# Attention and mixture-of-experts layer on one core: the first copies split in two, a constant moved to GpSimd, VectorE's and TensorE's order changed in a few steps

## The chip, the core and the metric

The kernel runs on one core of a Trainium2 chip. The metric is the device time in microseconds (us) of one execution; the kernel before took 376.66 us (median of three runs, 376.23 to 376.83). One further execution was recorded by the hardware profiler; all rows below come from it. Engines are named as the profile names them: PE is TensorE, PEld its weight loads, DVE VectorE, ACT ScalarE, POOL GpSimd, SP SyncE; SPq and ACTq are the queues from which SP and ACT issue transfers.

## The reference, cut to what matters

Four sequences of 512 tokens of width 128 go through one layer. All tensors are float32.

```python
h = layernorm(x)                                   # (x - mean) / sqrt(var + 1e-5), over 128
q, k, v = h @ Q_w[i] + Q_b[i], ...                 # 16 heads of width 64
p = softmax(where(causal, -1e5, q @ k.T / 8))      # 512 x 512 per head and sequence
x = x + sum_i (p @ v) @ O_w[i] + O_b
h = layernorm(x)
g = top-2 of softmax(h @ router_w.T), renormalised # 8 experts
u = h @ up_proj[e]                                 # 128 -> 256
x = x + sum_e g[e] * (silu(u[:128]) * u[128:]) @ down_proj[e]
```

## The kernel before

All products are made of float16 halves: a float32 value is split into a high half (rounded to float16) and a low half (what is left), and a product is three matmuls: high by high, high by low, low by high (lines 1226 to 1228). High halves are mostly written by ACT, low halves by DVE or POOL. Everything in SBUF is cut from one tensor, `arena`, so every row names it; PSUM has eight banks.

Attention runs in 32 steps, one pair of heads of one sequence each; `s` is a step, and `n0` to `n5` are the first six, whose order is written out by hand in the functions `first_steps` of each engine. From step 6 on `step(s)` issues work of several steps at once: the projections of `s`, the row maxima of `s - 2`, the exponentials of `s - 4`, probabilities times values of `s - 5`, the transposes of the result of `s - 6`. A step goes like this:

- PE projects queries and keys (`project`), ACT and DVE write their halves into the buffer `halves` (`halves_high`, line 799; `halves_low`, line 1055).
- Transfers copy `halves` into one of four slots of `stack` (`copies`, lines 375 and 376; slot 0's copies of one head are issued from ACT in `first_copies`, lines 640 and 641). A slot has four kinds: KLO and KHI (low and high half of the keys), QHL (low half of the queries, with the high half in the other 64 partitions) and QSH. `constants` (line 380) fill the other partitions of KLO and QSH once for each slot. `dup_done` counts the copies that have landed.
- PE makes the scores with queries on partitions from KHI and QHL alone (`scores_n`, line 1412), DVE their row maxima (`maxima`, line 1044), PE transposes those (`max_rows`, line 1362), ACT writes them down (`max_row`, line 716), and a small transfer puts them into the stack (`row`).
- PE makes the transposed scores from all four kinds (`scores_t`, lines 1395 to 1399), ACT the exponentials (`expo`, line 746) and their high halves (`high`, line 753), POOL the low halves (`low`, line 543; POOL also makes one high half, line 535). In the last four steps, which the code calls `shared`, DVE makes two of five low halves (line 1009). PE multiplies with the values (`attend`, lines 1428 to 1430). In these last steps DVE also splits the weights of the later stages (`later_low`, line 985) and adds the output bias to the residual (line 1001), both called from `fill`.
- DVE divides (`An`), PE transposes (line 1465), ACT and DVE write the halves of the attention's output (lines 785 and 1098), and `project_out` multiplies by the output weights.

Each engine works through its own list in order; semaphores alone tie the engines together. Matmuls on `identb` at line 1240 (`warm`) fill PE's time in the first microseconds. `statistics` makes mean and variance of a sequence on DVE, the last of its nine instructions adds 1e-5 (line 886); for sequences 1 to 3 POOL takes the inverse root (line 478) and normalises.

Behind attention come the second normalisation, the router and the experts, with 32 units (expert, sequence) in a pipeline of their own.

## Time and profile before

| | before |
|---|---|
| median of three runs | 376.66 us |
| the profiled execution | 375.7 us |
| its span, first to last instruction | 373.7 us |
| PE busy | 353.9 us (95%) |
| DVE busy | 315.5 us (84%) |
| ACT busy | 304.2 us (81%) |
| POOL busy | 276.8 us (74%) |
| granted TensorE clock, mean | 0.998 of full |

Busy shares are means over stages. Which engine sets the pace is read stage by stage: an engine whose row has no idle time in a stage sets it there; where every engine has some, the chain of waits has to be followed.

### The profile page before, as it was taken

To read this page: it belongs to the slowest core of one execution; us is meant where nothing else is said; L and a number is where in the kernel's file an instruction comes from. 1 tells how busy PE (TensorE), PEld (TensorE's weight loads), DVE (VectorE), ACT (ScalarE), POOL (GpSimd) and SP (SyncE) were. 2 spreads that over 40 slices of the span, in tenths; PEclk is the share of its full clock that TensorE was granted. 3 is DMA by queue.
4 is the path that set the end of the run, shared out by engine and by line. 5 is a ranking of instruction groups with operands and counts; after the bars stand their busy time and mean duration, and the time that the engine had idled before them with its cause. 6 is when DMAs were issued, how large, how long until landed. Compare 5 with 4: busy or idle time off the path is not lost. (4 is left out here: it accounts for less than half of the span.)

```text
span 373.7 us, 13269 instructions
## 1 busy us (share of the span) xinstructions
PE 353.9 (95%) x4933; PEld 266.9 (71%) x4933; DVE 315.5 (84%) x1184; ACT 304.2 (81%) x615; POOL 276.8 (74%) x269
## 2 busy tenths in 40 slices
PE   6577999999999999999999999999899999999994
PEld 2244677887787887787887777887699986666663
DVE  4589899999899999899999899998997578778567
ACT  3669799988999988899998999989993639988881
POOL 7625877788977788987778877787683127898893
PEclk9999999999999999999999999999999999999999
DMA  6987466443545443455776455445300000011011
GB/s 155 198 167 161 104 142 152 88 88 87 108 105 124 94 89 86 102 106 122 168 189 143 105 117 122 88 87 103 108 2 4 2 2 0 4 30 30 1 31 29
DMA packets 42800, 34.03 MB, mean 91 GB/s; under 512 B 9296, under 2 KB 42224, under 8 KB 42736
## 3 DMA queue, kind: packets, MB, share of 16 engines
q1 hardware_dynamic: 42272, 32.79, 39.5%
q8 instruction: 39, 0.64, 0.7%
q10 hardware_dynamic: 464, 0.40, 0.4%
q14 instruction: 25, 0.20, 0.2%
HBM read 5.85 MB, written 1.05 MB: 18 GB/s over the span
## 5 line engine op out<-in xcount | busy, mean ns | idle before, releaser
L543 POOL TENSOR_TENSOR arena<-arena 128x512 f16<-128x512 f32 x152 | 178.4, 1184 | 51.0 <-ACT arena L753 48.6
L1044 DVE CUSTOM_DVE_ANT_0 arena<-bank,arena 128x128 bf16<-128x128 f32 (+3 forms) x256 | 117.3, 486 | 3.6 <-issue 3.1
L1226 PE MATMUL bank<-arena 128*128 128x128 f16 (+2 forms) x526 | 115.5, 256 | 4.5 <-POOL arena L508 1.6
L1227 PE MATMUL bank<-arena 128*128 128x128 f16 (+2 forms) x526 | 117.0, 256 | 0.0
L1228 PE MATMUL bank<-arena 128*128 128x128 f16 (+2 forms) x526 | 115.6, 256 | 0.0
L746 ACT ACTIVATE arena<-bank 128x512 f32<-128x512 f32 x160 | 95.7, 599 | 19.6 <-PE bank L1399 19.0
L753 ACT ACTIVATE arena<-arena 128x512 f16<-128x512 f32 x128 | 82.2, 642 | 0.9 <-ACT arena L716 0.8
L1395 PE MATMUL bank<-arena 128*128 128x128 f16 (+3 forms) x256 | 76.1, 299 | 0.8 <-ACT arena L746 0.8
L1428 PE MATMUL bank<-arena 128*128 128x65 f16 x640 | 64.5, 194 | 0.9 <-issue 0.9
L1412 PE MATMUL bank<-arena 128*128 128x128 f16 (+3 forms) x256 | 60.6, 299 | 4.2 <-DMA arena<-arena 2.6
L1429 PE MATMUL bank<-arena 128*128 128x64 f16 x640 | 64.5, 193 | 0.0
L1430 PE MATMUL bank<-arena 128*128 128x65 f16 x640 | 64.3, 193 | 0.0
L1226 PEld LDWEIGHTS bank<-arena 128*128 128x128 f16 x526 | 51.1, 98 | 18.2 <-DVE arena L1055 2.7
L1228 PEld LDWEIGHTS bank<-arena 128*128 128x128 f16 x526 | 51.1, 98 | 15.0
L1055 DVE SCALAR_TENSOR_TENSOR arena<-bank,arena 128x512 f16<-128x512 f32 x64 | 47.7, 748 | 15.9 <-ACT arena L799 15.9
L1428 PEld LDWEIGHTS bank<-arena 128*128 128x128 f16 x640 | 58.7, 97 | 1.4 <-issue 1.0
L1429 PEld LDWEIGHTS bank<-arena 128*128 128x128 f16 x640 | 58.6, 98 | 0.3
L1430 PEld LDWEIGHTS bank<-arena 128*128 128x128 f16 x640 | 58.7, 97 | 0.0
L1227 PEld LDWEIGHTS bank<-arena 128*128 128x128 f16 x526 | 51.1, 98 | 9.5
L1396 PE MATMUL bank<-arena 128*128 128x128 f16 x256 | 55.9, 218 | 0.0
L1399 PE MATMUL bank<-arena 65*128 65x384 f16 (+1 forms) x192 | 52.8, 275 | 0.0
L799 ACT ACTIVATE arena<-bank,arena 128x512 f16<-128x512 f32 x64 | 43.6, 686 | 9.0 <-PE bank L1228 8.1
(111 smaller groups left out, 665.3 us busy)
## 6 DMA issues: line engine op xcount, KB each, us to landing
arena<-arena SPq DMA_DIRECT2D x63, 256.0 KB, 3.5
arena<-arena SPq DMA_DIRECT2D x71, 128.0 KB, 3.6
arena<-in_L_attn_x_dram SPq DMA_DIRECT2D x4, 256.0 KB, 3.7
arena<-in_L_ffn_up_proj_dram SPq DMA_DIRECT2D x2, 512.0 KB, 4.8
out_dram<-arena SPq DMA_DIRECT2D x8, 128.0 KB, 1.9
arena<-in_L_attn_O_w_dram SPq DMA_DIRECT2D x1, 512.0 KB, 4.7
arena<-in_L_ffn_down_proj_dram SPq DMA_DIRECT2D x1, 512.0 KB, 4.9
arena<-arena SPq DMA_DIRECT2D x29, 2.0 KB
```

Source lines behind the costliest of these rows:

```text
L543: g.tensor_tensor(Pl[:, n[1] % 2, u, :], P32[:, (5 * n[1] + u) % 4, :], Ph[:, n[1] % 2, u, :], ALU.subtract).then_inc(pl_done, 1)
L746: a.activation(P32[:, idx % 4, :], st_b[idx % 2][:, :], ACT.Exp, scale=1.0 / SC).then_inc(exp_done, 1)
L753: a.activation(Ph[:, m[1] % 2, u, :], P32[:, idx % 4, :], ACT.Identity).then_inc(pha_done, 1)
L1044: v.tensor_tensor_reduce(junk[:, idx % 2, first:first + n], sn_b[idx % 2][:, first:first + n], mask[:, S - n:S], -1.0 / SC, 3e38, ALU.add, ...
L1226: pe.matmul(dst, ah, bh, start=first, stop=False)
L1227: pe.matmul(dst, ah, bl, start=False, stop=False)
L1228: return pe.matmul(dst, al, bh, start=False, stop=last)
L1395: pe.matmul(dst, st[:, KHI, keys], st[:, QHL, rows], start=True, stop=False)
L1412: mm = pe.matmul(sn_b[idx % 2][:, first:first + P * (i + 1)], st[:, QHL, P * i:P * i + P], st[:, KHI, 0:P * (i + 1)], start=True, stop=True)
L1428: pe.matmul(dst, ph, vh, start=(j == 0), stop=False)
L1429: pe.matmul(dst[:, 0:DH], ph, vl, start=False, stop=False)
L1430: mm = pe.matmul(dst, pl, vh, start=False, stop=(j == i))
```

## The change

Four things are changed.

1. The copies of the first step. Before, one head's four kinds go from SP and the other's from ACT, both once all four halves are written. Now each queue first sends KHI and QHL, once the two high halves and the first low half are written, and then, as a transfer of its own with the new semaphore `rest_in`, KLO and QSH. The constants of slot 0 follow on SP. Who overwrites the buffer (ACT and DVE in step `n2`) and who reads KLO and QSH (PE's first `scores_t`) waits for `rest_in` too.
2. The addition of 1e-5 in the first normalisation of sequences 1 to 3 goes from DVE to POOL, ahead of the inverse root; the constant is a small tile, `eps`, that DVE writes first.
3. In the first steps PE transposes the maxima of `n0` before it makes the first scores of `n1`, and DVE writes the low half of sequence 1's input (`x_low(1)`) before two other pieces.
4. In the last attention steps DVE makes maxima ahead of low halves; `later_low(0)` waits for POOL's last low half of the step before it, and `later_low(1)` comes a step later.

SP's list at the start; line 375 copies four kinds, 376 the other partitions' two, 380 the constants (line 388 is the new second part, 377 and 378 the copies of later steps). Before:

```order
L375 DMA arena<-arena 64x4x512 [waits lo_done]
L376 DMA arena<-arena 64x2x512
L380 DMA arena<-arena 64x2x512 [waits const_done]
L380 DMA arena<-arena 64x2x512
L375 DMA arena<-arena 64x4x512 [waits lo_done]
L376 DMA arena<-arena 64x2x512
```

And now:

```order
L385 DMA arena<-arena 64x2x512 [waits lo_done,hi_done]
L386 DMA arena<-arena 64x2x512
L388 DMA arena<-arena 64x2x512 [waits lo_done]
L392 DMA arena<-arena 64x2x512 [waits const_done]
L392 DMA arena<-arena 64x2x512
L377 DMA arena<-arena 64x4x512 [waits lo_done]
L378 DMA arena<-arena 64x2x512
```

The first transfer has half its size and an earlier condition, and one transfer more stands ahead of the constants.

PE's list around the first transposes of maxima (1362 before, 1393 now; 1412 and 1445 are `scores_n`, 1233 and 1264 the transposes of sequence 1's input). Before:

```order
L1233 MATMUL bank<-arena 128x128 [waits xn_done]
L1233 MATMUL bank<-arena 128x128 x3
L1412 MATMUL bank<-arena 128x512 [waits max_done,dup_done1]
L1362 MATMUL bank<-arena 8x128 [waits max_done]
L1226 MATMUL bank<-arena 128x512 [waits lo_done,vl_done]
```

And now:

```order
L1264 MATMUL bank<-arena 128x128 [waits xn_done]
L1264 MATMUL bank<-arena 128x128 x3
L1393 MATMUL bank<-arena 8x128 [waits max_done]
L1445 MATMUL bank<-arena 128x512 [waits max_done,dup_done1]
L1257 MATMUL bank<-arena 128x512 [waits lo_done,vl_done]
```

The scores, which wait for the second step's copies (`dup_done1`), now stand behind the transpose.

DVE's list in the third and fourth step from the end of attention (1009 is the low half, 985 `later_low`, 1001 the bias, 1098 the output's low half; now 1038, 1012, 1030 and 1129). Before:

```order
L1009 TENSOR_TENSOR arena<-arena 128x512 [waits phd_done]
L985 SCALAR_TENSOR_TENSOR arena<-arena 128x1024 [waits w2h_done] x2
L1098 SCALAR_TENSOR_TENSOR arena<-bank,arena 128x512 [waits ath_done]
L1009 TENSOR_TENSOR arena<-arena 128x512 [waits pha_done]
L1066 RECIPROCAL arena<-bank 128x4 [waits norm_done,av_mm]
L1066 RECIPROCAL arena<-bank 128x4
L1071 TENSOR_TENSOR arena<-bank,arena 128x4x64 [waits rec_done,at_mm]
L1071 TENSOR_TENSOR arena<-bank,arena 128x4x64 [waits rec_done]
```

And now:

```order
L1038 TENSOR_TENSOR arena<-arena 128x512 [waits phd_done]
L1012 SCALAR_TENSOR_TENSOR arena<-arena 128x1024 [waits w2h_done,pl_done]
L1129 SCALAR_TENSOR_TENSOR arena<-bank,arena 128x512 [waits ath_done]
L1038 TENSOR_TENSOR arena<-arena 128x512 [waits pha_done]
L1097 RECIPROCAL arena<-bank 128x4 [waits norm_done,av_mm]
L1097 RECIPROCAL arena<-bank 128x4
L1102 TENSOR_TENSOR arena<-bank,arena 128x4x64 [waits rec_done,at_mm]
L1102 TENSOR_TENSOR arena<-bank,arena 128x4x64 [waits rec_done]
L1038 TENSOR_TENSOR arena<-arena 128x512 [waits phd_done]
L1012 SCALAR_TENSOR_TENSOR arena<-arena 128x1024 [waits w2h_done]
L1030 TENSOR_TENSOR arena<-arena 128x2048 [waits x2_in]
```

One of the two splits has a further wait (`pl_done`), the other stands a step later, ahead of the bias.

The diff, cut to what the text speaks of:

```diff
@@ SP: first_steps calls first_copies() instead of copies(n0) @@
+            def first_copies():
+                own, h = slice(0, DH), 0
+                sp.wait_ge(hi_done, 2)
+                sp.wait_ge(lo_done, 1)
+                sp.dma_start(stack[0:DH, 0, 1:3, h, :], halves[own, 0, 1:3, :]).then_inc(dup_done[0], 16)
+                sp.dma_start(stack[DH:P, 0, 1:3, h, :], halves[own, 0, 1:4:2, :]).then_inc(dup_done[0], 16)
+                sp.wait_ge(lo_done, 2)
+                sp.dma_start(stack[0:DH, 0, 0:4:3, h, :], halves[own, 0, 0:4:3, :]).then_inc(rest_in, 16)
@@ POOL: normalise @@
-                    pool.wait_ge(stat_done, 9 * (b + 1))
+                    pool.wait_ge(stat_done, 9 + 8 * b)
+                    pool.wait_ge(eps_done, 1)
+                    g.tensor_tensor(rstd[:, tiles], mv[:, tiles, 1], eps, ALU.add).then_inc(var_done, 1)
+                    pool.wait_ge(var_done, b)
@@ ACT: first_copies @@
+                act.wait_ge(hi_done, 2)
+                act.wait_ge(lo_done, 1)
+                act.dma_start(stack[0:DH, 0, 1:3, h, :], halves[own, 0, 1:3, :]).then_inc(dup_done[0], 16)
+                act.dma_start(stack[DH:P, 0, 1:3, h, :], halves[own, 0, 1:4:2, :]).then_inc(dup_done[0], 16)
                 act.wait_ge(lo_done, 2)
-                act.dma_start(stack[0:DH, 0, :, h, :], halves[own, 0, :, :]).then_inc(dup_done[0], 16)
-                act.dma_start(stack[DH:P, 0, 1:3, h, :], halves[own, 0, 1:4:2, :]).then_inc(dup_done[0], 16)
+                act.dma_start(stack[0:DH, 0, 0:4:3, h, :], halves[own, 0, 0:4:3, :]).then_inc(rest_in, 16)
@@ ACT halves_high and DVE halves_low, i == 0 @@
+                    if number(s) == 2:
+                        act.wait_ge(rest_in, 32)
@@ DVE: first_steps @@
                 maxima(n1, 0)
+                x_low(1)
+                maxima(n1, 1)
                 values_low(n2)
-                maxima(n1, 1)
-                x_low(1)
@@ DVE: fill @@
                 if c == STEPS + 2:
+                    low_wait(dve, minus(s, EXP + 1), 4)
                     later_low(0)
+                if c == STEPS + 3:
                     later_low(1)
@@ DVE: step @@
+                if live(w):
+                    maxima(w, 0)
                 if live(n) and shared(n):
                     dve.wait_ge(phd_done, count(n, 1, 1))
                     low(n, 3)
                 fill(s)
-                if live(w):
-                    maxima(w, 0)
...
+                if live(w):
+                    maxima(w, 4)
                 if live(m) and shared(m):
                     low(m, 1)
-                if live(w):
-                    maxima(w, 4)
@@ PE: first_steps @@
+                max_rows(n0)
                 scores_n(n1, 0)
-                max_rows(n0)
@@ PE: scores_t @@
+                if number(m) == 0 and u == 0:
+                    pe.wait_ge(rest_in, 32)
```

## Rows read from the trace of the kernel before

**Rows 1.** By stretch: length, busy PE, PEld, DVE, ACT, POOL; clock, DMA share, GB/s.

```profile
16.00:40.00 24.00, 17.27 (x137) 9.84 (x138) 19.32 (x83) 17.22 (x33) 13.20 (x13) 1.00 0.83 175
40.00:260.00 220.00, 218.89 (x3362) 171.98 (x3360) 199.93 (x820) 197.98 (x388) 178.89 (x172) 1.00 0.50 112
260.00:275.00 15.00, 12.91 (x228) 10.65 (x226) 13.14 (x39) 14.23 (x27) 10.02 (x10) 1.00 0.29 78
275.00:320.00 45.00, 45.00 (x689) 38.28 (x687) 34.46 (x103) 27.24 (x56) 20.68 (x18) 1.00 0.01 2
320.00:374.00 54.00, 48.80 (x478) 31.68 (x476) 38.92 (x109) 39.72 (x98) 43.26 (x37) 0.98 0.07 21
```

**Rows 2.** PE in order of time, 15.3 to 18.6: start, duration, instruction, idle before.

```profile
15.31 0.59 PE L1240 MATMUL bank<-arena 128*128 128x512 bf16 x2
18.48 0.38 PE L1412 MATMUL bank<-arena 128*128 128x512 f16 x1 [2.57 <-DMA arena<-arena]
```

**Rows 3.** Lines 640 and 641: issue time, start, and time to landing.

```profile
L640 ACTq DMA_DIRECT2D arena<-arena x1: 744/744/744, 11.8 to 11.8; - x1
DMA to landing us min/median/max: 4.9/4.9/4.9
...
L641 ACTq DMA_DIRECT2D arena<-arena x1: 1269/1269/1269, 12.6 to 12.6; - x1
DMA to landing us min/median/max: 5.7/5.7/5.7
```

**Rows 4.** DVE in order of time, before the first copies.

```profile
10.40 1.41 DVE L1055 SCALAR_TENSOR_TENSOR arena<-bank,arena 128x512 f16<-128x512 f32 x2 [1.01 <-ACT arena L799]
```

**Rows 5.** ACT in order of time, 11.6 to 26.2.

```profile
11.67 0.59 ACT L723 ACTIVATE arena<-bank 128x512 f16<-128x512 f32 x1
...
20.43 0.69 ACT L799 ACTIVATE arena<-bank,arena 128x512 f16<-128x512 f32 x1
...
26.14 0.63 ACT L609 ACTIVATE arena<-arena 128x512 f16<-128x512 f32 x1 [1.37 <-issue]
```

**Rows 6.** PE in order of time, 22.9 to 24.3.

```profile
22.93 0.38 PE L1412 MATMUL bank<-arena 128*128 128x512 f16 x1
24.20 0.27 PE L1362 MATMUL bank<-arena 128*8 128x128 f32 x1 [0.89 <-DVE arena L1044]
```

**Rows 7.** Line 376, the copies of the second step, 16 to 20.

```profile
L376 SPq DMA_DIRECT2D arena<-arena x2: 626/627/628, 16.9 to 18.4; - x2
DMA to landing us min/median/max: 4.0/4.1/4.2
```

**Rows 8.** DVE in order of time, around 28.

```profile
28.11 0.75 DVE L1055 SCALAR_TENSOR_TENSOR arena<-bank,arena 128x512 f16<-128x512 f32 x1 [0.85 <-ACT arena L799]
```

**Rows 9.** Line 478, POOL's inverse root: shortest, median and longest.

```profile
L478 POOL TENSOR_TENSOR arena<-arena x3: 1007/1012/1041, 16.6 to 141.2; 128x4 f32<-128x4 f32 x3
```

**Rows 10.** PE in order of time, 261 to 274, the rows with a wait.

```profile
261.53 0.39 PE L1412 MATMUL bank<-arena 128*128 128x512 f16 x1 [0.25 <-DVE arena L1044]
...
266.62 0.27 PE L1362 MATMUL bank<-arena 128*8 128x128 f32 x1 [0.53 <-DVE arena L1044]
...
270.64 0.19 PE L1428 MATMUL bank<-arena 128*128 128x65 f16 x1 [0.91 <-issue]
...
273.81 0.34 PE L1395 MATMUL bank<-arena 128*128 128x384 f16 x1 [0.22 <-ACT arena L746]
```

**Rows 11.** DVE in order of time, 265 to 269.

```profile
265.18 0.68 DVE L1009 TENSOR_TENSOR arena<-arena 128x512 f16<-128x512 f32 x1
...
268.30 1.22 DVE L985 SCALAR_TENSOR_TENSOR arena<-arena 128x1024 f16<-128x1024 f32 x1
```

**Rows 12.** Line 543, POOL's low halves: 250 to 300, then 268.6 to 269.6 alone.

```profile
L543 POOL TENSOR_TENSOR arena<-arena x17: 1154/1162/2917, 249.1 to 283.6; 128x512 f16<-128x512 f32 x17
...
L543 POOL TENSOR_TENSOR arena<-arena x1: 1948/1948/1948, 268.6 to 268.6; 128x512 f16<-128x512 f32 x1
```

**Rows 13.** ACT in order of time, around 267.4.

```profile
267.39 0.60 ACT L746 ACTIVATE arena<-bank 128x512 f32<-128x512 f32 x1 [0.20 <-PE bank L1399]
```

More of the change, by code:

```diff
@@ L124, in build @@
         minus_half = f32(cut(QT), QT)
+        eps = f32(cut(QT), QT)
         an_at = cut(S)
@@ L216, in build @@
         part_done, add_done, half_done = sem("part_done"), sem("add_done"), sem("half_done")
-        table_done = sem("table_done")
+        table_done, eps_done = sem("table_done"), sem("eps_done")
+        rest_in, var_done = sem("rest_in"), sem("var_done")
         def count(n, per, plus):
@@ L372, in copies @@
                 wait(sp, st_mm, count(s, 5, -15))
-                for h in range(1 if number(s) == 0 else 2):
+                for h in range(2):
                     own = slice(DH * h, DH * h + DH)
@@ L390, in first_steps @@
             def first_steps(n0, n1, n2, n3, n4, n5):
-                copies(n0)
+                first_copies()
                 sp.wait_ge(const_done, 3)
@@ L878, in statistics, with aggregates, spread @@
                 spread(b, done)
-            def spread(b, done):
-                dve.wait_ge(done, 9 * b + QT)
+            def aggregates(b, done, first):
+                dve.wait_ge(done, first + QT)
                 for t in range(QT * b, QT * b + QT):
                     v.bn_aggr(mv[:, t, :], stats[:, t, :]).then_inc(done, 1)
+            def spread(b, done):
+                aggregates(b, done, 9 * b)
                 dve.wait_ge(done, 9 * b + 2 * QT)
-                v.tensor_scalar(rstd[:, QT * b:QT * b + QT], mv[:, QT * b:QT * b + QT, 1], EPS, None,
+                v.tensor_tensor(rstd[:, QT * b:QT * b + QT], mv[:, QT * b:QT * b + QT, 1], eps,
                                 ALU.add).then_inc(done, 1)
@@ L909, in weights_low @@
                                        ALU.mult, ALU.subtract).then_inc(wl_done, 1)
+            v.memset(eps, EPS).then_inc(eps_done, 1)
+            dve.wait_ge(eps_done, 1)
             dve.wait_ge(x_in[0], 16)
@@ L926, in first_steps @@
                 dve.wait_ge(x_in[1], 16)
-                statistics(1, xraw, stat_done)
+                sums(1, xraw, stat_done)
+                aggregates(1, stat_done, 9)
                 halves_low(n1, 0)
@@ L1052, in halves_low @@
                     wait(dve, dup_done[r], halfcount(s, 64, 0))
+                    if number(s) == 2:
+                        dve.wait_ge(rest_in, 32)
                 dve.wait_ge(hi_done, count(s, 2, i + 1))
@@ L1108, in step @@
                     if number(s) == LEAD * b - 4:
-                        spread(b, stat_done)
+                        aggregates(b, stat_done, 9 + 8 * (b - 1))
             dve.wait_ge(const_done, 3)
```

## The prediction

> **What bounds the kernel now.** I read the busy times by stretch first [rows 1]. Between 40 and 260 us PE is busy 218.89 of 220.00 us, between 275 and 320 us all 45.00: there the matmuls set the pace, and no edit here takes one away. PE loses time in three places: 24.00 - 17.27 = 6.7 us from 16 to 40, 2.1 us from 260 to 275, 5.2 us behind 320. The change touches the first two. Since PE is saturated behind each, I take it that what PE wins there, it keeps to the end, one for one.
>
> Next, the start. In PE's order of time the filler matmuls end at 15.31 + 0.59 = 15.90, and the first scores start at 18.48 behind an idle 2.57 us, released by a transfer [rows 2]. The last transfer of that step is line 641, issued at 12.6, landed 5.7 us later, at 18.3; the one ahead of it on the same queue, with four kinds instead of two, was issued at 11.8 and landed after 4.9 us, at 16.7 [rows 3]. So the first copies bind. Behind them the order of time shows one chain to follow: maxima on DVE, their transpose on PE, which waits 0.89 us for DVE [rows 6], the row written and sent by ACT, which stands 1.37 us in issuing it [rows 5], and DVE, which waits 0.85 us for ACT's high half [rows 8].
>
> Then the end of attention. PE waits 0.25 and 0.53 us for DVE's maxima, 0.91 us ahead of a product with values (released by nothing that the profile names, so I look for it among POOL's low halves), and 0.22 us for ACT [rows 10]. ACT is busy 14.23 of 15.00 us there [rows 1], and its one wait that the rows show is 0.20 us for PE [rows 13].
>
> **The first copies, in two parts.** The condition falls earlier: DVE's two low halves run from 10.40 to 11.81, the first is written at about 10.40 + 1.41/2 = 11.1 [rows 4]. SP can issue 0.7 us earlier. ACT's queue can't: ahead of its transfers stands the split of the values, which starts at 11.67 [rows 5], so its first transfer comes at 11.7 instead of 11.8. Its bytes fall from four kinds and two to two and two. What has to land from ACT's queue is then as much as its first transfer alone carried before, and that landed at 16.7. A little of that goes to SP's earlier transfers, which have passed by then, and a little is lost to a second issue of 0.6 to 0.7 us: I take 16.4. PE is ready at 15.90, so the first scores start at 16.5 instead of 18.48: 2.0 us. Bounds: all the 2.57 us, if it lands by 15.9; and 0.5 us, if the shorter pair keeps line 641's 5.7 us from its own issue at 12.3, and lands at 18.0.
>
> The Trainium skill (page "DMA: Bandwidth & Descriptors", section "Issuing engines are not separate DMA queues") says that transfers issued by different engines run on the same 16 DMA engines and interleave, and that a second issuer saves little but the sequencer's time. Here the DMA share of 0.83 and the 5.7 us against 4.9 us agree [rows 1, 3]. By it SP's next transfers, which are issued before ACT's second one lands, share the engines with it, and the gain is smaller than the bytes say; what that would come to is rival (c).
>
> Three things take some back. First, the second step's copies: they are issued from 16.9 to 18.4 for line 376 and land 4.1 us later, at about 22.5 [rows 7], and only their condition, not this edit, moves them. PE asked for them at 22.93 [rows 6], and 2.0 us earlier it would stand for them with the transposed maxima behind. The swap on PE puts the transpose first: at 24.20 - 2.0 = 22.2 it goes, the scores at 22.3 to 22.5, so the chain keeps its gain, and DVE's next maxima come some 0.2 us late. DVE's 0.85 us of waiting for ACT [rows 8] lies behind them, so I count 0.1. Had the order stayed, 0.3 more would be lost. Second, the halves of the third step now wait for the second part. ACT asks for that at 20.43 - 2.0 = 18.4 [rows 5]; the part is the third on its queue, as line 641 was the last before, and lands near 18.3 plus a few tenths. I count 0.1; if it lands 5.7 us behind an issue at 13.0, that is 18.7, 0.3. Third, the row's own transfer: ACT's 1.37 us of issuing may be longer or shorter by half; left at zero. The third constant transfer on SP stands ahead of copies that wait until DVE is done anyway: zero. x_low(1) earlier lets PE's third values go sooner, but the chain goes through ACT and DVE: zero.
>
> Start: 2.0 - 0.1 - 0.1 = 1.8 us, bounds 0.3 and 2.6.
>
> **The constant on POOL.** DVE loses three small additions. POOL gets three, no row shows one: the nearest is the inverse root on the same four columns, 1.01 us [rows 9], and the other end is zero. The first one counts most, since PE's transposes of sequence 1 need what POOL makes of it. They stand directly ahead of 22.93, and PE idles 0.89 us a little later [rows 6]; with the scores moved behind the transpose of maxima, that wait takes in nearly the whole 1.0 us if need be. Zero. In sequences 2 and 3 POOL has 41 of 220 us free [rows 1]. Zero.
>
> **The end of attention.** Maxima ahead of low halves: the low half at 265.18 takes 0.61 of its 0.68 us out of the way of the last maxima [rows 11], and PE's waits of 0.25 and 0.53 go, 0.78 us together [rows 10]. The wait on POOL: POOL's low half at 268.6 takes 1.95 us where 1.16 is the median [rows 12], and beside it runs DVE's split from 268.30 to 269.52 [rows 11]. With DVE held back it takes 1.16, and PE's 0.91 us shrinks by 0.8. PE alone would win 1.6. But ACT's exponentials stand between: in this stretch ACT has 15.00 - 14.23 = 0.77 us free in all [rows 1], so PE, which needs each exponential of the next step, will find itself waiting at 273.81 for what it no longer waits for at 270.64. I take 0.7 us. Bounds: 1.6, if ACT's list gives way, and 0, if the low halves that now come later hold ACT's exponentials, which need their buffer free, by as much.
>
> The Trainium skill (page "SBUF — State Buffer", section "SBUF: two separate sides") calls the port pair that GpSimd and VectorE share an exclusive lock: a VectorE operation with two inputs in SBUF and a GpSimd one block each other for whole instructions. The 1.95 us agree: 269.52 + 1.16 = 270.68, and the row ends at 270.5 [rows 11, 12]. By it the edit does not end the collisions but moves the second split to the next step, beside other low halves of POOL. By that the end's gain could fall to its lower bound.
>
> **Sum.** 1.8 + 0.7 = 2.5 us. The profiled execution of 375.7 us (span 373.7, 2.0 around it) becomes 373.2. It lies 1.0 below the median of 376.66; taken off the median, 2.5 gives 374.2 us.
>
> **Rivals.** (a) Only the start pays: ACT, at 95% busy, keeps the pace from 260 to 275 us, and the moved split hits POOL a step later. 376.66 - 1.8 = 374.9. For it speaks ACT's share; against it that ACT did wait for PE. (b) Both pay in full, 2.6 + 1.2 = 3.8 with ACT's 0.77 us and some of PE's order won: 372.9. For it: half the bytes, SP's earlier issue. (c) The first copies land hardly earlier, since ACT's queue starts as late as before and is served behind SP's: 0.5 - 0.2 + 0.7 = 1.0, 375.7; with the end lost too, 376.4. For it speaks the 5.7 us of line 641, which carried just as many bytes as the new second transfer. (d) Slower: the second part of the copies comes behind SP's constants on shared DMA engines and holds ACT at its first high half of the third step, with everything behind on the hand-written order. Up to 18.4 it costs nothing, up to 20.43 it eats the gain, beyond it each microsecond is a loss; at 23.0 the loss is 2.6, less 0.7 from the end: 378.6. The longest landing near it, 5.7 us, gives 18.7, which speaks against it. (e) The change does something else than it says: a wait stands where it blocks; the order shows none on PE or ACT but `rest_in`.
>
> **How the numbers follow.** Forecast 0.50; (a) 0.18, (b) 0.12, (c) 0.15, (d) and (e) 0.05. The range takes the forecast, (a), (b) and the better half of (c): 372.8 to 375.9. A measurement of this kernel tells 0.2% (0.75 us) from no change. Faster holds the forecast, (a), (b) and half of (c): 0.87. Within 0.2%: the rest of (c) and a part of (d), 0.08. Slower: 0.05.
>
> **What would show it.** In the changed profile: the first scores at 16.2 to 16.8 with an idle of 0.3 to 0.9 us; the first exponential's stage, and all behind it, 1.8 us earlier at 40 us; ACT's first high half of the third step with no or a short wait on a transfer; the transpose of maxima near 22.2 with the scores behind it. Late: POOL's low half that took 1.95 us at 1.16, PE's 0.53 gone, 0.91 gone or near 0.1, and a longer wait for ACT near 273; PE full from there on. It is wrong if the scores still start past 17.5, if PE idles anew between 40 and 260 us, or if the stretch from 260 to the end isn't shorter.

## The result, and the profile of the changed kernel

The changed kernel takes 372.23 us (median of 6 runs, 371.88 to 373.46); the kernel before, run beside it on the same chip, 376.75 us (6 runs, 375.72 to 378.95). The ratio is 0.9886, with an interval of 0.9864 to 0.9909: 3.4 to 5.1 us faster. The forecast was 374.2 with a range down to 372.8. The direction was right; the size was 2.0 us short, and the time lies 0.6 us below the range.

The profiled execution took 372.28 us, with a span of 370.4 us: 3.3 us under the span of 373.7 us before, while the medians lie 4.5 us apart. Two questions follow: which parts of the change give 3.3, and where the other 1.2 come from.

The busy times by stretch, in the columns of [rows 1]:

```profile
16.00:40.00 24.00, 19.11 (x160) 10.92 (x158) 20.88 (x86) 19.37 (x36) 14.14 (x15) 1.00 0.84 180
40.00:260.00 220.00, 219.77 (x3380) 173.24 (x3376) 199.35 (x828) 198.79 (x390) 180.77 (x174) 1.00 0.51 114
260.00:275.00 15.00, 13.60 (x250) 11.75 (x248) 12.91 (x30) 14.62 (x28) 10.78 (x9) 1.00 0.15 39
275.00:320.00 45.00, 45.00 (x662) 36.80 (x660) 36.09 (x107) 27.32 (x60) 21.08 (x19) 1.00 0.01 2
```

Against [rows 1], PE lost 6.7 us from 16 to 40 and now loses 4.9: the start pays. From 260 to 275 it loses 1.4 instead of 2.1. The surprise is the second row: PE, which I had called full from 40 to 260, lost 1.1 us there before and loses 0.23 now.

Three places in PE's order of time measure this without the error of a fixed stretch: the first scores, the first transposes of the attention output, and the last of them.

| kernel | first scores | first transposes | last transposes | between them | span |
|---|---|---|---|---|---|
| before | 18.5 | 48.4 | 292.7 | 244.3 | 373.7 |
| changed | 16.6 | 46.5 | 289.4 | 242.9 | 370.4 |
| copies alone (e1) | 16.2 | 46.4 | 290.8 | 244.4 | 371.7 |
| constant alone (e3) | 18.5 | 48.6 | 292.1 | 243.5 | 373.3 |
| changed without constant (e8) | 16.2 | 46.1 | 289.8 | 243.7 | 370.6 |
| maxima first alone (e5) | 19.1 | 49.0 | 292.9 | 243.9 | 373.9 |

From the last transposes to the end of the span both kernels take 81.0 us. So the 3.3 us are 1.9 at the start and 244.3 - 242.9 = 1.4 in between. The difference between first and last transposes repeats well: in nine other profiles with neither part 2 nor part 4 it is 244.2 to 244.4, and in four others with both (e9, e10, e12 and e13) 242.8 to 243.0. A tenth or two of it can be read.

**The start.** The new copies: duration of issuing in ns, time of issue, and time to landing.

```profile
L656 ACTq DMA_DIRECT2D arena<-arena x1: 752/752/752, 11.8 to 11.8; - x1
DMA to landing us min/median/max: 2.7/2.7/2.7
...
L657 ACTq DMA_DIRECT2D arena<-arena x1: 880/880/880, 12.6 to 12.6; - x1
DMA to landing us min/median/max: 3.1/3.1/3.1
...
L659 ACTq DMA_DIRECT2D arena<-arena x1: 623/623/623, 13.5 to 13.5; - x1
DMA to landing us min/median/max: 4.3/4.3/4.3
```

They are issued at the times of [rows 3] and land after 2.7 and 3.1 us instead of 4.9 and 5.7: the pair is there at 15.7. The second of SP's pair is there at 12.6 + 3.9 = 16.5:

```profile
L386 SPq DMA_DIRECT2D arena<-arena x1: 606/606/606, 12.6 to 12.6; - x1
DMA to landing us min/median/max: 3.9/3.9/3.9
```

ACT's second part lands at 17.8, and nothing waits for it. In this profile the filler ahead of the scores began 0.58 us later than in the profile of the kernel before:

```profile
14.60 1.89 PE L1271 MATMUL bank<-arena 128*128 128x512 bf16 x8
```

It began at 14.02 there. So PE was ready for the scores at 16.49, not at 15.90, and idled 0.15 us. Over all twenty profiles this start lies between 14.01 and 14.60, within one kernel too: 14.02 in the first profile of the kernel before, 14.60 in a later one (b1 below). The 1.9 us thus compare nearly the earliest start with the latest. Like with like, the first transposes come at 48.4 and 46.4 (kernel before and e1, filler from 14.02 and 14.04), or at 49.0 and 46.5 (e5 and the changed kernel, from 14.56 and 14.60): 2.0 to 2.5 us. PE's waits that follow, in its order of time, cut to two:

```profile
22.36 0.27 PE L1393 MATMUL bank<-arena 128*8 128x128 f32 x1 [1.21 <-DVE arena L1073]
26.10 0.38 PE L1428 MATMUL bank<-arena 128*128 128x512 f16 x1 [0.85 <-DMA arena<-arena]
```

The transpose of maxima has come from 24.20 [rows 6] to 22.36. Line 1428, the first transposed scores, now waits for a transfer, the first row's, issued at 23.02.

**The end of attention**, PE's waits, against [rows 10]:

```profile
263.16 0.27 PE L1393 MATMUL bank<-arena 128*8 128x128 f32 x1 [0.20 <-DVE arena L1073]
264.59 0.39 PE L1428 MATMUL bank<-arena 128*128 128x512 f16 x1 [0.18 <-ACT arena L764]
267.00 0.20 PE L1461 MATMUL bank<-arena 128*128 128x65 f16 x1 [0.73 <-DVE arena L1038]
270.30 0.34 PE L1428 MATMUL bank<-arena 128*128 128x384 f16 x1 [0.29 <-ACT arena L764]
```

The waits of 0.25 and 0.53 for maxima have become 0.20. The 0.91 has not gone; it is 0.73, at the same product with values, and its releaser is DVE's low half. That row, DVE's next and POOL's around them:

```profile
265.31 1.63 DVE L1038 TENSOR_TENSOR arena<-arena 128x512 f16<-128x512 f32 x1 [0.65 <-POOL arena L550]
266.86 1.21 DVE L1012 SCALAR_TENSOR_TENSOR arena<-arena 128x1024 f16<-128x1024 f32 x1
...
265.24 1.16 POOL L558 TENSOR_TENSOR arena<-arena 128x512 f16<-128x512 f32 x1
267.14 1.96 POOL L558 TENSOR_TENSOR arena<-arena 128x512 f16<-128x512 f32 x1 [0.75 <-ACT arena L771]
```

In the code's order, POOL's row at 265.24 is the fifth low half of its step, the one that [rows 12] show at 1948 ns beside `later_low(0)`. It takes 1.16 now, as intended. But two other collisions stand here. DVE's fourth low half of the same step takes 1.63 us instead of 0.68 beside it, begun 0.07 us later; PE's product waits for both and so for DVE's, until 266.94. And `later_low(0)` now stretches POOL's next low half, the first of the step behind, to 1.96. In the kernel before that one took 2.04, beside `later_low(1)`.

### The profile page after: what moved, and what is told of

It reads as the page before. It is cut to its first block and busy times, and to the rows that moved or that the text cites. A ratio compares the mean times of both kernels' runs of the same rounds, so it can differ in the third digit from the quotient of the medians.

```text
span 370.4 us, 13280 instructions
## 1 busy us (share of the span) xinstructions
PE 354.1 (96%) x4933; PEld 267.5 (72%) x4933; DVE 314.9 (85%) x1182; ACT 304.1 (82%) x615; POOL 278.3 (75%) x272
## 5 line engine op out<-in xcount | busy, mean ns | idle before, releaser
L558 POOL TENSOR_TENSOR arena<-arena 128x512 f16<-128x512 f32 x152 | 178.8, 1187 | 48.6 <-ACT arena L771 46.4
L764 ACT ACTIVATE arena<-bank 128x512 f32<-128x512 f32 x160 | 95.9, 600 | 19.0 <-PE bank L1432 18.6
L1086 DVE SCALAR_TENSOR_TENSOR arena<-bank,arena 128x512 f16<-128x512 f32 x64 | 47.8, 749 | 16.9 <-ACT arena L819 16.5
```

What stands on the lines that cost most here:

```text
L558: g.tensor_tensor(Pl[:, n[1] % 2, u, :], P32[:, (5 * n[1] + u) % 4, :], Ph[:, n[1] % 2, u, :], ALU.subtract).then_inc(pl_done, 1)
L764: a.activation(P32[:, idx % 4, :], st_b[idx % 2][:, :], ACT.Exp, scale=1.0 / SC).then_inc(exp_done, 1)
```

## The experiments

Each edit is relative to the kernel named, and is cut to its deciding lines; the parts of the change are those of its list. First scores, first and last transposes are the places of the table above.

### Which parts give the 3.3 us

**e1**: the kernel before with part 1 alone.

```diff
-                copies(n0)
+                first_copies()
```

> The kernel before with the first copies split in two alone (with their waits on the second part); PE keeps the scores of the second step ahead of the transpose of the maxima. Theory: the copies are most of the gain at the start, the order matters little: PE's first scores start at 16.5 or earlier, and the step to 40 us is 1.5 to 1.9 us shorter, the time 1.5 us shorter. Rival: the order is needed as well, since PE stands for the second step's copies (landed at 22.4) before it can transpose the maxima: then 0.3 to 0.5 us less, 1.2 us.

Measured: 373.98 us (373.57 to 376.62, 8 runs), ratio 0.9921 (0.9896 to 0.9947). First scores 16.2, first transposes 46.4, difference 244.4 (244.3 before). The copies give 2.0 us and nothing behind the start.

**e2**: e1 and part 3.

```diff
+                max_rows(n0)
                 scores_n(n1, 0)
-                max_rows(n0)
```

> The kernel before with the split copies and both changes of order in the first steps (transposed maxima ahead of the second step's scores on PE, x_low(1) earlier on DVE). Theory: all of the start's gain, 1.8 us at 40 us as in the changed kernel; the waits of 0.34 us at 87 and 143 us stay, and so do those from 261 us on. The time is 1.8 to 2.0 us shorter. Rival (something at the start shortens the middle too): 2.5 us or more.

Measured: 374.42 us (373.55 to 375.19, 6 runs), ratio 0.9926 (0.99 to 0.9953): no better than e1. Its profile has a wait of 2.23 us for the first row, which is taken up below.

**e3**: the kernel before with part 2 alone.

```diff
+                    g.tensor_tensor(rstd[:, tiles], mv[:, tiles, 1], eps, ALU.add).then_inc(var_done, 1)
+                    pool.wait_ge(var_done, b)
```

> The kernel before with the addition of 1e-5 for sequences 1 to 3 on GpSimd alone. Theory: PE's two waits of 0.34 us for DVE's low half at 87 and 143 us are DVE's addition and the wait ahead of it, so they go, and the time is 0.5 to 0.7 us shorter. Rival, as the prediction had it: zero, within 0.2 us, and the two waits stay.

Measured: 376.17 us (375.05 to 377.72, 12 runs), ratio 0.9982 (0.9962 to 1.0002). The ratio can't tell it from nothing; the trace can. PE's order of time in the kernel before has these two rows, a quarter and half of the way through attention:

```profile
87.09 0.23 PE L1226 MATMUL bank<-arena 128*128 128x128 f16 x1 [0.34 <-DVE arena L1055]
...
143.44 0.23 PE L1226 MATMUL bank<-arena 128*128 128x128 f16 x1 [0.34 <-DVE arena L1055]
```

Both are the first projection product of a sequence, waiting for a low half of DVE. Why that low half is late stands in DVE's order of time, and in POOL's beside it:

```profile
83.71 1.09 DVE L886 TENSOR_SCALAR arena<-arena 128x4 f32<-128x4 f32 x1
86.28 0.74 DVE L1055 SCALAR_TENSOR_TENSOR arena<-bank,arena 128x512 f16<-128x512 f32 x1
140.07 1.09 DVE L886 TENSOR_SCALAR arena<-arena 128x4 f32<-128x4 f32 x1
...
82.50 2.28 POOL L543 TENSOR_TENSOR arena<-arena 128x512 f16<-128x512 f32 x2 [0.35 <-ACT arena L753]
138.86 2.27 POOL L543 TENSOR_TENSOR arena<-arena 128x512 f16<-128x512 f32 x2 [0.36 <-ACT arena L753]
```

The kernel's six other operations of line 886 take 0.17 to 0.30 us; these two take 1.09, as does the longest in e1, e2, e5, e6 and e8. They end at 84.80 and 141.16, and POOL's low halves beside them at 82.50 + 2.28 = 84.78 and at 141.13. So the small operation of DVE is held until POOL's large one is through, and the low half behind it starts at 86.28 with no idle time of DVE, too late for PE. In e3 DVE idles 0.54 us for ACT ahead of that low half: it no longer binds. In e3 and in the changed kernel PE has no wait between 84 and 90 or 138 and 146; in e1, e2, e5 and e6, which leave the constant on DVE, both stay. The difference is 243.5 instead of 244.3, and e3's busy times from 40 to 260 are, with 219.41 of PE instead of 218.89:

```profile
40.00:260.00 220.00, 219.41 (x3372) 172.63 (x3371) 198.43 (x821) 198.62 (x389) 179.70 (x174) 1.00 0.50 113
```

**e8**: the changed kernel without part 2, the same from the other side.

```diff
-                    g.tensor_tensor(rstd[:, tiles], mv[:, tiles, 1], eps, ALU.add).then_inc(var_done, 1)
-                    pool.wait_ge(var_done, b)
```

> The changed kernel with the addition of 1e-5 back on DVE; everything else as changed. Theory: the parts add up, so this is 2.5 us faster than the kernel before (1.8 at the start, 0.7 at the end), which is the sum of the prediction, and the two waits of 0.34 us at about 85 and 141 us are back. Rival: the same 4.5 us as the changed kernel, by medians; then the addition isn't the missing term.

Measured: 372.74 us (372.38 to 374.49, 6 runs), ratio 0.9891 (0.9863 to 0.992). By medians that is 3.9 us under the kernel before, not 2.5 as I expected; the gap of the medians is again larger than that of the profiles (3.1). The difference is 243.7 instead of 242.9, and both waits are back, the first of them:

```profile
84.83 0.23 PE L1246 MATMUL bank<-arena 128*128 128x128 f16 x1 [0.35 <-DVE arena L1075]
```

So the constant is worth 0.7 to 0.8 us in the traces (the two waits are 0.34 or 0.35 each), with and without the rest of the change. By time alone neither run tells it from nothing. The addition itself costs POOL next to nothing (line 491; duration in ns, shortest, median, longest):

```profile
L491 POOL TENSOR_TENSOR arena<-arena x3: 199/200/215, 16.9 to 139.0; 128x4 f32<-128x4 f32 x3
```

**e5** and **e6**: the kernel before with one half of part 4 each. e5 has only the maxima ahead of low halves, e6 only the two `later_low`.

```diff
 e5
+                if live(w):
+                    maxima(w, 0)
                 if live(n) and shared(n):
                     dve.wait_ge(phd_done, count(n, 1, 1))
                     low(n, 3)
 e6
+                    low_wait(dve, minus(s, EXP + 1), 4)
                     later_low(0)
+                if c == STEPS + 3:
                     later_low(1)
```

> The kernel before with VectorE's maxima ahead of its low halves in the last attention steps, and nothing else. Theory (ScalarE keeps the pace from 265 to 274 us, so what counts is when its list of exponentials starts): PE's waits of 0.25 at 261.5 and 0.53 at 266.6 fall to 0.2 in all, ScalarE's list starts 0.6 earlier, the wait of 0.91 for the low half stays, and the time from PE's first to its last transpose of the attention's output, 244.3 us before, becomes 243.7. Rival (the stalled low half is the tighter end): 244.2, no gain.

> The kernel before with the wait for GpSimd ahead of the first split and the second split a step later, and nothing else. Theory (ScalarE keeps the pace there): PE's 0.91 us wait at 270.6 goes, but PE waits for ScalarE's exponentials a little later instead, and the time between PE's first and last transpose of the attention's output stays 244.3 to 244.1. Rival (GpSimd's low half is what binds): 0.5 to 0.9 us less, 243.4 to 243.8.

Measured: e5 375.87 us (375.17 to 377.35, 12 runs), ratio 0.997 (0.9948 to 0.9992), difference 243.9; e6 375.96 (375.38 to 378.33, 12 runs), ratio 0.9982 (0.996 to 1.0004), difference 244.5. The maxima's order gives 0.4; moving the splits alone gives nothing. In e5 the wait of 0.91 is already the 0.73 for DVE's low half. In e6 it is gone, and PE waits for ACT a few us later:

```profile
275.61 0.38 PE L1397 MATMUL bank<-arena 128*128 128x512 f16 x1 [0.35 <-ACT arena L746]
276.52 0.34 PE L1397 MATMUL bank<-arena 128*128 128x384 f16 x1 [0.29 <-ACT arena L746]
```

This is what the prediction said of ACT: behind the wait that an edit ends stands ACT's list, and takes it back. Both halves together give 0.6 to 0.7 (e8's 243.7 against 244.3 before and 244.4 in e1).

**e9**: the changed kernel without part 3.

```diff
-                max_rows(n0)
                 scores_n(n1, 0)
+                max_rows(n0)
```

> The changed kernel without the two changes of order in the first steps (PE's transpose of maxima ahead of the second step's scores, x_low(1) earlier). Theory: the copies of the second step land at 21.8 to 22.4, where PE asks for them at about 21.5, and the maxima aren't finished before 22, so the order is worth 0.1 us or less: within 0.3 us of the changed kernel. Rival, the prediction's: 0.3 us slower, since the transpose stands behind the copies.

Measured: 372.45 us (372.40 to 373.48, 5 runs), ratio 0.9874 (0.9848 to 0.99), difference 242.8. Against the changed kernel's 372.23 that is no difference these runs can tell; with e2 against e1, part 3 is worth nothing that shows.

### Whether the end has more to give

**e10**: the changed kernel with ACT's `later_high(1)` and `(2)` a step later each, which takes 1.06 us off ACT's list where PE waits; DVE's `later_low(1)` goes a step later too, beside `(2)` and `(3)`.

```diff
-                if STEPS < number(s) <= STEPS + 4:
-                    later_high(number(s) - STEPS - 1)
+                for i in {STEPS + 1: (0,), STEPS + 3: (1,), STEPS + 4: (2, 3)}.get(number(s), ()):
+                    later_high(i)
```

> The changed kernel with ScalarE's high half of the second of the four later weights a step later (with the third and fourth moved together into the step behind) and VectorE's low half of it beside the other two. Theory: in the step before the pace is ScalarE's, so 1.06 us less on its list there lets PE's waits near 267 and 270 us go: time between PE's first and last transpose of the attention's output 242.9 becomes 242.0 to 242.5. Rival (PE's remaining waits are VectorE's and GpSimd's): 242.9 or, if the moved splits hold the output's low halves, more.

Measured: 372.64 us (372.41 to 373.34, 5 runs), ratio 0.988 (0.9856 to 0.9904), difference 243.0. ACT has the room, and stands idle in it, waiting for the same low half of DVE that holds PE:

```profile
267.22 0.60 ACT L764 ACTIVATE arena<-bank 128x512 f32<-128x512 f32 x1 [1.00 <-DVE arena L1037]
```

So freeing ACT's list alone gives nothing, as the stretched low half holds PE and ACT alike.

**e11**: the changed kernel with the fifth low half of the last steps on DVE instead of POOL, to take the collision away. The wait of `later_low(0)` for POOL falls away with it.

```diff
-        PL_DVE = [1, 3]
-        PL_POOL = [0, 2, 4]
+        PL_DVE = [1, 3, 4]
+        PL_POOL = [0, 2]
```

> The changed kernel, but in the last four attention steps VectorE makes the fifth low half too, right behind the fourth, and GpSimd two of five instead of three; VectorE's wait for GpSimd ahead of the first split falls away with it. Theory: in the changed kernel VectorE's fourth low half and GpSimd's fifth start together and hold each other (1.63 us instead of 0.69, 0.73 us of waiting on PE at 267.0, and ScalarE's next exponential waits for the same buffer), and that binds this stretch together with ScalarE's list. With both on VectorE they take 1.3 us in a row: PE's wait falls from 0.73 to 0.3 to 0.4, and the time between PE's first and last transpose of the attention's output from 242.9 to 242.5. Rival (ScalarE's list alone binds): 242.9.

Measured: 373.31 us (372.99 to 374.35, 6 runs), ratio 0.9917 (0.9892 to 0.9941): about 1 us slower than the changed kernel; its difference is 243.6. The collision stays, at another pair (DVE's low half of line 1037 takes 1.67 us at 262.86), and PE waits 1.00 us for ACT at 265.27. The 0.73 stays open as a possible gain; neither edit found it.

### Where the other 1.2 us come from

The median of the kernel before lies 0.6 to 1.7 us above its fastest run, from set to set; that of the changed kernel 0.35. Two theories: the landing of the first row's small transfer beside large copies, and something only the kernel before has.

**e12**: the changed kernel with six filler matmuls instead of eight ahead of the first scores, to see whether the filler costs.

```diff
-                warm(8)
+                warm(6)
```

> The changed kernel with six filler matmuls of 128x512 ahead of the first scores instead of eight. Theory: the first scores still wait for the last of the first copies, which lands at 16.1 to 16.5, so PE is idle 0.4 us longer and the time is the same within 0.3 us. Rival (PE's filler now binds the start): 0.4 us shorter.

Measured: 372.48 us (371.98 to 373.70, 6 runs), ratio 0.9892 (0.9868 to 0.9917): no gain. Its profiled execution was its slowest of six, and shows one cause. PE's order of time, then the windows behind it (columns of [rows 1]):

```profile
27.26 0.55 PE L1428 MATMUL bank<-arena 128*128 128x512 f16 x1 [2.52 <-DMA arena<-arena]
...
26.00:28.00 2.00, 0.74 (x4) 0.44 (x5) 1.80 (x5) 1.87 (x4) 0.33 (x2) 0.83 0.68 156
28.00:30.00 2.00, 2.00 (x13) 1.39 (x12) 1.09 (x7) 1.23 (x2) 1.46 (x2) 0.50 0.43 87
```

The row, issued at 22.5, is missing until 27.26, 1.7 us longer than in the changed kernel's profile; and after that idle time the granted clock is 0.50, the lower of its levels (1.2 instead of 2.4 GHz), for some 3.4 us in all. The matmul that takes 0.38 us there takes 0.55 here. e2 (a wait of 2.23) and e6 (2.25) show the same 0.50 behind their waits; e9, after 1.14, too.

**e13**, **e14**, **e15**: the changed kernel, the kernel before and e1, each with the second half of the third step's copies held until the row has landed.

```diff
+                    if number(s) == 2 and h == 1:
+                        sp.wait_ge(shift_in[0], 16)
```

> The changed kernel, with the second head's copies of the third step held on SyncE until the first row of maxima has landed. It asks whether the executions that lie 1 to 3 us above the fastest come from that small transfer: in the traces it lands 3.1 us after its issue in fast ones and 4.0 to 5.6 in slow ones, with those copies in flight. Theory: the row lands in 2.5 to 3.1 us every time, and the runs lie within 0.6 us of each other; the held copies cost 0 to 1.5 us, since PE asks for them 4 us later. Rival (the scatter comes from elsewhere, as the clock at the start): runs spread over 1.5 us as before.

> The kernel before with the same copies held until the first row has landed. Theory: the kernel before has its runs 1.2 us above its fastest in the median because the row is often late; here they lie within 0.8 us of each other, and the held copies cost 0.5 to 2 us against the fastest of the kernel before. Rival (the scatter comes from elsewhere): 375.5 to 379 as before, plus the cost.

> The kernel before with the first copies split, and the second head's copies of the third step held until the first row has landed. Theory (the scatter of the kernel before has two sources, the first copies and the row, and each of the two edits takes one away): its runs lie within 0.8 us of each other, at 373.5 to 374.3. Rival (something else scatters): 373.5 to 376.6 as with the split copies alone.

Measured: e13 372.24 us (371.89 to 372.42, 6 runs), ratio 0.9882 (0.986 to 0.9903); e14 377.01 (375.86 to 378.96, 12 runs), ratio 1.0006 (0.9984 to 1.0028); e15 373.93 (373.52 to 374.54, 5 runs), ratio 0.9943 (0.993 to 0.9957). In the changed kernel the scatter shrinks from 1.6 to 0.5 us and its median stays; between e1 and e15 it shrinks from 3.1 to 1.0. In the kernel before it does not shrink: 3.1 us, against 2.7 in the runs beside it. Ranges of five to eight runs are weak evidence, but they agree with the traces: the row is a large part of the scatter once the copies are split, and not of the kernel before's. e15 misses the 0.8 us that I expected by little.

**b1**, **b2**, **b3**: the kernel before, unchanged, three more profiles, to see a long execution.

```diff
 (no edit)
```

> The kernel before, once more, to see in a trace of its own what a slower execution of it does. Theory (transfers of the first 30 us land late): in an execution above 376.5 us PE's first scores start after 18.5 or its first transposed scores after 28.7, and the step to 48 us holds all of the difference; from 48 us on the trace is as before. Rival: the difference lies behind 48 us or in PE's clock at the start (at most 0.6 us).

> As the look before it: the same kernel, the same two theories. An execution near 375.7 should show 2.6 us of idle at the first scores and none at the first transposed scores.

> As the two looks before it: the same kernel, the same two theories.

Measured: 378.36, 377.87 and 378.18 us; the nine runs beside them lie at 375.52 to 376.37. Why all three profiled executions came out long and none of the nine did is open. Here is PE's order of time in b1 and its windows (same columns; the clock is the third number from the end):

```profile
19.12 1.01 PE L1412 MATMUL bank<-arena 128*128 128x512 f16 x3 [2.63 <-DMA arena<-arena]
26.25 0.27 PE L1362 MATMUL bank<-arena 128*8 128x128 f32 x1 [0.90 <-DVE arena L1044]
...
19.00:20.00 1.00, 0.88 (x4) 0.47 (x5) 0.25 (x2) 0.00 (x0) 0.92 (x2) 0.50 1.16 238
20.00:21.00 1.00, 1.00 (x13) 1.00 (x11) 0.86 (x4) 0.00 (x0) 0.40 (x1) 0.50 1.07 266
21.00:22.00 1.00, 1.00 (x6) 0.51 (x5) 0.40 (x4) 0.55 (x1) 0.00 (x0) 0.50 1.08 214
22.00:23.00 1.00, 1.00 (x5) 0.45 (x4) 0.22 (x2) 0.49 (x2) 0.00 (x0) 0.89 0.98 199
```

In the profile that the prediction read, the same four windows have a clock of 1.00, and the three scores matmuls take 0.59 us instead of 1.01. The idle time ahead of them is nearly the same (2.57 there, 2.63 here). From the first scores to the transpose of maxima b1 takes 7.1 us, the first profile 5.7, with no wait of PE more. So 1.4 of b1's 2.2 us more of span are the clock's; 0.6 lie ahead of the scores, where its filler began at 14.60 instead of 14.02. The wait that the copies' split removes leaves the lower clock behind it in some executions and not in others: in b1, b2 and b3, and not in the first profile, e3, e5, e6 and e14, which wait 2.6 to 2.7 us there.

Over the 87 runs of the kernel before beside the experiments, 49 have spans up to 374.4, 16 lie between 374.6 and 375.4, and 22 from 375.5 to 376.4; each of the 22 has a mean granted clock of 0.993, where b1 to b3 have 0.992 and 0.993. The clock of a run without a profile doesn't say where it fell, but it can be counted. Of all runs that keep the long wait (these 87, e3, e5, e6 and e14), 28 of 135 have 0.993 or less; of those with split copies (the changed kernel, e1, e2, e8 to e13 and e15), 2 of 59.

**f1** and **f2**: the kernel before with ten more fillers ahead of the first scores, alone (f1) and with e14's hold (f2).

```diff
-                warm(8)
+                warm(18)
```

> The kernel before with one edit: ten more of the filler matmuls that TensorE does ahead of the first scores (18 where there were 8; their product is read by nobody). In the profiled execution of the kernel before TensorE waits 2.57 us there, at granted clock 1.00 throughout; in two of the slower executions (378.36 and 377.87 us) it waits 2.63 us and the granted clock then stands at 0.50, from 19 to about 22.7 us, and the transposed maxima start 1.45 us later. Ten matmuls of 0.24 us (six took 1.46 us) cover 2.4 of the 2.57 us. Theory CLOCK (the kernel before is scattered because in part of its executions the clock falls to its lower level in that wait, which the changed kernel doesn't have): the slow stretch goes, the idle time ahead of the first scores is under 0.5 us with a granted clock of 1.00 from 19 to 23, the fastest execution stays (375.4 to 375.9) and the median comes from 376.7 down to 375.8 to 376.3. Rival ROW (the scatter is that of the first row's transfer, as in the slower executions of the copies): the median and the slowest stay where the kernel before beside it has them. Rival COST (the filler runs past the constants' landing): all executions are 0.2 to 0.5 us longer.

> The kernel before with both edits: ten more filler matmuls ahead of the first scores, and the copies that follow the first row's transfer held until that row has landed. The second edit alone left the kernel before as scattered as it was (377.01, 375.86 to 378.96), and in the changed kernel it removed the scatter (371.89 to 372.42). Theory TWO SOURCES (the clock in the wait ahead of the first scores, and the row's landing): with both gone the executions lie within 0.6 us of one another, from 375.5 to 376.2, the median at 375.8; then the changed kernel's gain over it is 3.5 to 3.7 us, near the 3.3 us that the two profiled spans show and the 3.6 us between the fastest of each. Rival THIRD SOURCE: the range stays at 2 us or more and the median above 376.4; then the last 1.1 us of the gain by medians stay open.

Measured: f1 376.51 us (375.89 to 377.49, 10 runs), ratio 0.9996 (0.9978 to 1.0014); f2 376.31 (376.05 to 377.36, 10 runs), ratio 0.9985 (0.9965 to 1.0005); the kernel before beside them 376.65 (375.25 to 378.50, 19 runs). Both medians miss what I expected. The profiles show the filler doing its work: the wait is 0.51 and 0.37 us, the clock 1.00 from 19 to 24, and f2's last transposes are at 292.7, as before. But f2's span is 374.3, not 373.7. The 0.6 are at the very end. SP's issues of the last output, and the queues of the last 11 us, in f2 (kind, packets, MB, share):

```profile
370.82 1.56 SPq L436 DMA_DIRECT2D out_dram<-arena  x2
...
q1 hardware_dynamic: 544, 0.26, 8.3%
q8 instruction: 1, 0.02, 0.6%
```

In the kernel before the two issues take 0.89 us and no instruction fetch stands there; an instruction fetch falls beside them in f2. The same happens in b3, which is the kernel before without an edit:

```profile
372.82 1.70 SPq L434 DMA_DIRECT2D out_dram<-arena  x2
```

In the four profiles with a fetch within 0.25 us of the first of these issues (b3, e11, f1 and f2) the two take 1.52 to 1.70 us; in the other sixteen, where it comes some 2 us earlier or not at all in the last 8 us, they take 0.89. So the 0.6 us fit the size of the rival COST, but neither by its mechanism nor, as b3 shows, by something that only the longer program has; whether the fillers make it more frequent is open. The scatter did shrink. Spans from 375.5 up: 2 of 20 with the filler, 5 of 19 beside them. None of the 20 has a mean clock of 0.993 or less, and those 5 of the 19 have. With the counts above, 2 of 79 runs with a short wait against 28 of 135 with the long one, this ties the lower clock to the wait. What it is worth in the median is another question, taken up below.

## Why the prediction was right and wrong

By its steps:

- *Start, 1.8 us.* The number was met, partly by luck: 1.9 in the traces, scores at 16.64, in the range given (16.2 to 16.8). Its parts were not. ACT's pair landed at 15.7, not 16.4, and SP's at 16.5 came last; PE was ready 0.6 us later than in the profile that I read, which I had no term for, and so idled 0.15 instead of 0.3 to 0.9. With the early start (e1) the first scores gain 2.3 and the first transposes 2.0. By the rule on shared DMA engines (the Trainium skill, "DMA: Bandwidth & Descriptors", "Issuing engines are not separate DMA queues") SP's transfers would cost ACT's pair time. What was taken off the queues outweighed that: the transfer of line 657 took 3.1 us where line 641's took 5.7, with the same bytes but two kinds instead of four ahead of it on each queue. Rivals (c) and (d) fall.
- *What the swap on PE saves, 0.3.* Not seen: e2 against e1, and e9 against the changed kernel, show no difference.
- *The constant, zero.* **This step failed.** I priced only what POOL gains in work (bounds 0 and 1.01; it is 0.20) and called DVE's additions small without reading their rows. Two of them take 1.09 us, held beside POOL's low halves, ahead of the low half for which PE waits at 87.09 and 143.44. I had the sign that something was there: 220 - 218.89 = 1.1 us of idle PE [rows 1], which I rounded to "full". e3 and e8 put 0.7 to 0.8 us on it.
- *End of attention, 0.7.* The size was right (0.6 to 0.7), the account half right. The maxima's waits shrank from 0.78 to 0.20 (e5), POOL's low half of 1.95 takes 1.16, ACT takes back what `later_low` gives (e6): as said. Not as said: the 0.91 became 0.73, not 0.1, since DVE's own low half, brought beside POOL's by the new order, now ends last. The lock of the shared ports (the Trainium skill, "SBUF — State Buffer", "SBUF: two separate sides") fits these durations to 0.14 us: DVE's low half begins at 265.31, POOL's ends at 265.24 + 1.16 = 266.40, so by it DVE's would end at 266.40 + 0.68 = 267.08, and it ends at 266.94. The prediction's sentence that by it the collisions move rather than end was what happened, without taking the gain.
- *One for one to the end.* Right: 81.0 us from the last transposes to the end, in both.
- *The subtraction from the median.* **This failed too.** The sum of one profile was taken off the median of the runs. With the missed 0.7 the sum is 3.3 and gives 373.4 off the median of 376.66; measured are 372.2. The profiled execution of before was one without the lower clock; the median holds some with it. In the 87 later runs the median span is 374.2, 0.5 above the profiled one, and the time outside the span is 2.3 us by median (1.8 to 3.0); in the changed kernel's six runs the median span is 370.35 and 1.9 lie outside. 374.2 - 370.35 = 3.85, and 0.4 outside: 4.25 of the 4.5. Of the 0.5 the lower clock gives 0.2 in the median: without the 22 runs the median span is 374.0. For the other 0.3 the profiles suggest the late start (the profiled execution of before had nearly the earliest of all), but no run without a profile shows its start. For the 0.4 outside the span, and the last 0.25 between sets of runs, I have no mechanism; both stay open.

The range was too narrow below for the same two reasons: no term for an edit that I held at zero, and none for the runs that the profile doesn't show. The first is shown by e3 and e8; the second is in part open. Rival (b), at 372.9, came nearest by number, but not by its mechanism, since both its terms were overstated (2.6 and 1.2 against 1.9 and 0.7) and the constant was not among them.

No experiment beats the changed kernel's 372.23. e13 equals it with less scatter.

## What to carry to other kernels

When work is moved from one engine to another, price both ends: what the new engine pays, and what the work really took on the old one, row by row, since a tiny operation can be held for a large one's time; ask of every idle microsecond of a "full" engine which row it is. In this kernel the early wait for a transfer cost its own length and, in part of the executions, the clock behind it. Compare the profiled span with the spans of all runs before taking a sum off the median. And moving a large operation to avoid a collision between VectorE and GpSimd helps only as far as nothing else on the other engine starts in its new place.

## What the runs showed of the hardware

- The same wait of TensorE (2.57 and 2.63 us) was followed by a granted clock of 1.00 in one profile and of 0.50 for 3.4 us, from 18.8 to 22.2, in another. Of the waits for the first row, one of 0.85 us was followed by 1.00, one of 1.14 (e9) and those of 2.2 to 2.5 us (e2, e6, e12) by 0.50.
- An addition on 128x4 values, 0.17 to 0.30 us on VectorE by itself, took 1.09 us twice beside a low half of GpSimd, and ended within 0.03 us of it.
- The same 2 KB row, sent beside large copies, let PE wait 0.85 us in one execution and 2.52 in another; with the neighbours held (e13) the wait was 0.62, the six runs lay within 0.5 us, and the median stayed (372.24 against 372.23).
- On 128x4 values POOL's addition takes 0.20 us, its inverse root 1.01.
- DVE's bias of 128x2048 takes 2.28 us where it begins 0.4 us before a low half of POOL, which then takes 2.92 (line 1001, kernel before), and 3.25 us where POOL's began 0.9 us before it (line 1030, changed kernel).
- The last two output transfers take 1.52 to 1.70 us to issue in the four profiles with an instruction fetch beside them, and 0.89 in the sixteen others; one of the four is an unchanged kernel.
